# Patch filter of a four-layer image kernel: ScalarE forms the first of nine taps, TensorE convolves five of eight rows

### What does this kernel compute?

```python
y = jnp.einsum('oc,bchw->bohw', w_in, x)                      # 48 -> 288 channels
f = jnp.fft.rfft2(yp) * fft_mask[None]                        # 8 x 8 patches
yp = jnp.fft.irfft2(f, s=(P, P))
...
y = lax.conv_general_dilated(y, w_dw, window_strides=(1, 1), padding=((1, 1), (1, 1)), ..., feature_group_count=C2)
x1, x2 = jnp.split(y, 2, axis=1)
g = jax.nn.gelu(x1, approximate=False) * x2
return jnp.einsum('oc,bchw->bohw', w_out, g)
```

### Which lines change?

TensorE takes five rows of each group's slab_a in place of six, and VectorE three in place of two. The first of the nine taps on VectorE's rows (a plain product with a weight) is formed by ScalarE, at the end of the second half of the group's own transform; VectorE begins with the second tap. TensorE's nine taps are spread otherwise: one each behind the second and the fourth mixing product of each half.

```diff
+LATER = TAPS - 1
-PE_ROWS = 6
+PE_ROWS = 5
-TAPS_BESIDE = ((range(0, 2), range(2, 4)), (range(0), range(4, TAPS)))
+TAPS_BESIDE = ((range(0, 2), range(2, 3), range(3, 4), range(4, 5)), (range(5, 6), range(6, 7), range(7, 8), range(8, TAPS)))
...
                     nc.tensor.matmul(ps_y[:, t % 2, 0:MIX], spec[:, t, :], w_in[:, :], start=True,
                                      stop=True).then_inc(mixed, 1)
+                    if conv and t % 2:
+                        depthwise(r - 1, 1 - ph, TAPS_BESIDE[hf][2 + t // 2])
...
+            def first_taps(r, ph):
+
+                act.wait_ge(placed, r * PLACES + PLACES)
+                act.wait_ge(halo, r * HALOS + HALOS)
+                wait_past(act, gated, 2 * (r - 1))
+                for first, acc, slab, w, row0, nrow in ((first_c, acc_c, slab_c, dwc, 0, HALF),
+                                                        (first_a, acc_a, slab_a, dwa, PE_ROWS, PATCH - PE_ROWS),
+                                                        (first_b, acc_b, slab_b, dwb, 0, PATCH)):
+                    nc.scalar.activation(acc[:, ph, 0:nrow, :], slab[:, ph, row0:row0 + nrow, 0:W], ACT.Copy,
+                                         scale=w[:, 0:1]).then_inc(first, 1)
...
                 if hf == 1:
                     join(r, ph)
+                    first_taps(r, ph)
...
-            def tap(sem, acc, slab, w, k, t, ph, row0, nrow):
-
-                if t > 0:
-                    dve.wait_ge(sem, k * TAPS + t)
+            def tap(sem, first, acc, slab, w, k, t, ph, row0, nrow):
+
+                if t == 1:
+                    dve.wait_ge(first, k + 1)
+                else:
+                    dve.wait_ge(sem, k * LATER + t - 1)
                 src = slab[:, ph, row0 + t // 3:row0 + t // 3 + nrow, t % 3:t % 3 + W]
                 out = acc[:, ph, 0:nrow, :]
-                if t == 0:
-                    ins = nc.vector.tensor_scalar(out, src, w[:, t:t + 1], None, ALU.mult)
-                else:
-                    ins = nc.vector.scalar_tensor_tensor(out=out, in0=src, scalar=w[:, t:t + 1], in1=out,
-                                                         op0=ALU.mult, op1=ALU.add)
-                ins.then_inc(sem, 1)
...
+                nc.vector.scalar_tensor_tensor(out=out, in0=src, scalar=w[:, t:t + 1], in1=out, op0=ALU.mult,
+                                               op1=ALU.add).then_inc(sem, 1)
...
             def iteration(r, ph, out=True):
                 k, kph = r - 1, 1 - ph
-                for t in range(2):
-                    taps(k, kph, t)
+                taps(k, kph, 1)
                 if out:
                     gates(r - 2, ph)
                 tap_c_rows(k, kph, 2)
```

More of the change, by code:

```diff
@@ L810, in patch_filter_layer @@
                                "inverted", "placed", "halo"))
-        conv_a, tap_a, tap_b, tap_c, gelu_a, gelu_c, gated, product, added, counted = (
-            n.sem(s) for s in ("conv_a", "tap_a", "tap_b", "tap_c", "gelu_a", "gelu_c", "gated", "product", "added",
+        conv_a, tap_a, tap_b, tap_c, first_a, first_b, first_c, gelu_a, gelu_c, gated, product, added, counted = (
+            n.sem(s) for s in ("conv_a", "tap_a", "tap_b", "tap_c", "first_a", "first_b", "first_c", "gelu_a", "gelu_c", "gated", "product", "added",
                                "counted"))
@@ L979, in convolved @@
                 wait_past(act, conv_a, k + 1)
-                wait_past(act, tap_a, (k + 1) * TAPS)
+                wait_past(act, tap_a, (k + 1) * LATER)
             def halos(r, ph):
@@ L986, in halos @@
                 nc.scalar.copy(slab_a[:, ph, 0:2, :], slab_a[:, 1 - ph, SLAB - 2:SLAB, :]).then_inc(halo, 1)
-                wait_past(act, tap_b, (r - 1) * TAPS)
+                wait_past(act, tap_b, (r - 1) * LATER)
                 nc.scalar.copy(slab_b[:, ph, 0:2, :], slab_b[:, 1 - ph, SLAB - 2:SLAB, :]).then_inc(halo, 1)
-                wait_past(act, tap_c, (r - 1) * TAPS)
+                wait_past(act, tap_c, (r - 1) * LATER)
                 nc.scalar.copy(slab_c[upper, ph, 0:2, :], slab_c[lower, 1 - ph, HALF:HALF + 2, :]).then_inc(halo, 1)
@@ L1018, in gelus_dve @@
             def gelus_dve(k, ph):
-                act.wait_ge(tap_a, k * TAPS + TAPS)
+                act.wait_ge(tap_a, k * LATER + LATER)
                 wait_past(act, product, k)
@@ L1025, in gelus_c @@
             def gelus_c(k, ph, bases=(0, 64), ncol=BLK):
-                act.wait_ge(tap_c, k * TAPS + TAPS)
+                act.wait_ge(tap_c, k * LATER + LATER)
                 wait_past(act, product, k)
@@ L1085, in _, with tap_c_rows @@
         def _(dve):
-            def tap(sem, acc, slab, w, k, t, ph, row0, nrow):
-                if t > 0:
-                    dve.wait_ge(sem, k * TAPS + t)
+            def tap(sem, first, acc, slab, w, k, t, ph, row0, nrow):
[3 more added lines that the diff above has]
+                    dve.wait_ge(sem, k * LATER + t - 1)
                 src = slab[:, ph, row0 + t // 3:row0 + t // 3 + nrow, t % 3:t % 3 + W]
                 out = acc[:, ph, 0:nrow, :]
-                if t == 0:
-                    ins = nc.vector.tensor_scalar(out, src, w[:, t:t + 1], None, ALU.mult)
-                else:
-                    ins = nc.vector.scalar_tensor_tensor(out=out, in0=src, scalar=w[:, t:t + 1], in1=out,
-                                                         op0=ALU.mult, op1=ALU.add)
-                ins.then_inc(sem, 1)
[L1099 to L1105, removed]
+                nc.vector.scalar_tensor_tensor(out=out, in0=src, scalar=w[:, t:t + 1], in1=out, op0=ALU.mult,
+                                               op1=ALU.add).then_inc(sem, 1)
+            def tap_c_rows(k, ph, t):
+                tap(tap_c, first_c, acc_c, slab_c, dwc, k, t, ph, 0, HALF)
             def tap_a_rows(k, ph, t):
-                if t == 0:
-                    wait_past(dve, gelu_a, GELUS * (k - 1))
-                tap(tap_a, acc_a, slab_a, dwa, k, t, ph, PE_ROWS, PATCH - PE_ROWS)
+                tap(tap_a, first_a, acc_a, slab_a, dwa, k, t, ph, PE_ROWS, PATCH - PE_ROWS)
             def tap_b_rows(k, ph, t):
-                tap(tap_b, acc_b, slab_b, dwb, k, t, ph, 0, PATCH)
+                tap(tap_b, first_b, acc_b, slab_b, dwb, k, t, ph, 0, PATCH)
             def taps(k, ph, t):
@@ L1121, in gates @@
                 dve.wait_ge(gelu_a, GELUS * k + (GELUS if ncol > BLK else 1))
-                dve.wait_ge(tap_b, k * TAPS + TAPS)
+                dve.wait_ge(tap_b, k * LATER + LATER)
                 nc.vector.tensor_tensor(gate_a[:, 0:ncol], gate_a[:, 0:ncol],
@@ L1125, in gates @@
                 dve.wait_ge(gelu_c, 2 * k + (2 if ncol > BLK else 1))
-                dve.wait_ge(tap_c, k * TAPS + TAPS)
+                dve.wait_ge(tap_c, k * LATER + LATER)
                 m = min(ncol, BLK)
@@ L1185, in _ @@
                     iteration(i * 2 + ph, ph)
-            for t in range(TAPS):
+            for t in range(1, TAPS):
                 taps(NPR - 1, 1, t)
@@ L1197, in _ @@
             dve.wait_ge(made, 4 + TAPS)
-            for t in range(TAPS):
-                tap(tap_b, acc_b, slab_b, dwb, NPR, t, 0, 0, 1)
-                tap(tap_c, acc_c, slab_c, dwc, NPR, t, 0, 0, 1)
+            for first, acc, slab, w in ((first_b, acc_b, slab_b, dwb), (first_c, acc_c, slab_c, dwc)):
+                nc.vector.tensor_scalar(acc[:, 0, 0:1, :], slab[:, 0, 0:1, 0:W], w[:, 0:1], None, ALU.mult).then_inc(first, 1)
+            for t in range(1, TAPS):
+                tap(tap_b, first_b, acc_b, slab_b, dwb, NPR, t, 0, 0, 1)
+                tap(tap_c, first_c, acc_c, slab_c, dwc, NPR, t, 0, 0, 1)
             gates(NPR, 0, W)
```

### Where does the old version spend its time?

The page is one execution under the profiler, slowest core; times in us unless marked ns, Lnnn a source line. Parts: engine busy times, 40 slices in busy tenths (PEclk is TensorE's granted clock), DMA queues, the critical chain, the costliest instruction groups (busy, mean ns, idle before and its releaser), DMA issues. The chain is left out here.

```text
span 7452.3 us, 170062 instructions
## 1 busy us (share of the span) xinstructions
PE 6165.9 (83%) x69312; PEld 2678.7 (36%) x69312; DVE 6842.9 (92%) x6229; ACT 5237.6 (70%) x5318; POOL 3428.3 (46%) x1801
## 2 busy tenths in 40 slices
PE   6899999999999999899768888888888888866330
PEld 3333333333333333366323333333333333333220
DVE  7799999999999999899789999999999999986776
ACT  3388888888888888633468888888888888842000
POOL 2000000000000000000169999999999999974777
PEclk9899999999999999999889999999999999987665
DMA  2200000000000000000110000000000000022333
GB/s 42 61 8 8 8 11 8 8 8 8 8 8 11 8 8 8 4 6 6 34 48 6 6 6 6 6 6 6 6 6 6 6 6 6 6 57 74 83 84 81
DMA packets 130880, 146.51 MB, mean 20 GB/s; under 512 B 52524, under 2 KB 111692, under 8 KB 129244
## 3 DMA queue, kind: packets, MB, share of 16 engines
q1 hardware_dynamic: 104160, 82.28, 4.1%
q0 software_dynamic: 24576, 50.36, 2.6%
q10 hardware_dynamic: 1440, 3.75, 0.3%
HBM read 98.55 MB, written 37.75 MB: 18 GB/s over the span
## 5 line engine op out<-in xcount | busy, mean ns | idle before, releaser
L1790 POOL TENSOR_TENSOR k_image<-k_image,s_b 128x1024 f32<-128x1024 f32 x1152 | 2701.0, 2355 | 118.4 <-ACT k_image L1703 83.7
L710 ACT ACTIVATE att_prob<-att_scores,a_bound,a_temp 128x1024 f32<-128x1024 f32 x2048 | 2354.7, 1201 | 422.3 <-PE att_scores L653 422.3
L721 DVE TENSOR_TENSOR att_prob_lo<-att_prob 128x1024 f16<-128x1024 f32 x2048 | 2428.9, 1237 | 139.2 <-ACT att_prob L710 122.7
L638 POOL TENSOR_TENSOR k_image<-k_image,att_rden 48x512 f32 x32 | 67.7, 2116 | 2989.4 <-DVE att_rden L733 2989.4
L1703 ACT COPY k_image<-h_du 128x1024 f32<-128x1024 f32 x1152 | 1166.1, 1012 | 322.9 <-PE h_du L1637 322.5
L1753 DVE TENSOR_TENSOR_SCAN h_state_odd<-h_keep,k_image 128x1024 f32<-128x1024 f32 x576 | 1373.9, 2494 | 0.4 <-ACT h_keep L1709 0.3
L653 PE MATMUL att_scores<-att_queries,att_keys 32*128 32x512 f16 (+1 forms) x20480 | 1294.5, 378 | 21.2 <-DMA att_queries<-qk_halves 18.6
L1709 ACT ACTIVATE h_keep<-h_keep,h_decay 128x1024 f32<-128x1024 f32 x1152 | 1256.7, 1091 | 75.6 <-PE h_keep L1626 52.0
L670 PE MATMUL att_sums<-att_prob,a_values 128*64 128x512 bf16 x8192 | 1125.4, 395 | 0.0
L1626 PE MATMUL h_keep<-h_rows,h_spread 128*128 128x512 bf16 x2304 | 700.0, 386 | 510.5 <-DVE h_state_odd L1753 262.9
L1637 PE MATMUL h_du<-h_rows,h_spread 128*128 128x512 bf16 x2304 | 701.8, 386 | 35.5 <-DMA h_rows<-parts 33.2
(11 more groups left out here) (295 smaller groups left out, 7014.1 us busy)
## 6 DMA issues: line engine op xcount, KB each, us to landing
y_rows<-h_y_sb SPq DMA_DIRECT2D x1024, 3.0 KB
att_queries<-qk_halves SPq DMA_DIRECT2D x124, 128.0 KB, 2.2
parts<-t_part SPq DMA_DIRECT2D x48, 192.0 KB, 2.5
h_rows<-parts SPq DMA_DIRECT2D x128, 72.0 KB
b_shared<-cells,b_index POOLq DMA_INDIRECT x512, 2.6
qk_halves<-qkv_hi SPq DMA_DIRECT2D x128, 48.0 KB, 1.6
cells<-b_shared SPq DMA_DIRECT2D x4, 1536.0 KB, 5.3
att_keys<-qk_halves SPq DMA_DIRECT2D x32, 128.0 KB, 2.4
```

Of the source, the lines that this page charges most:

```text
L710: nc.scalar.activation(prob[:, u % RING, :], scores[:, u % SLOTS_S, :], ACT.Exp, bias=bound[:, 0:1], scale=temp[:, 0:1]).then_inc(prob_rea ...
L721: nc.vector.tensor_tensor(prob_lo[:, u % RING, :], prob[:, u % RING, :], prob_hi[:, u % RING, :], ALU.subtract).then_inc(low_ready, 1)
L1790: nc.gpsimd.tensor_tensor(drive[k % 3], du_sb[k % 3], b[:, c * CH:(c + 1) * CH], ALU.mult).then_inc(drive_ready, 1)
```

### How fast was the old version?

| | |
|---|---|
| runs | 7455.96, 7456.32, 7459.39 us |
| the profiled execution's own time | 7454.56 us |
| its span | 7452.3 us, 170062 instructions |
| VectorE busy | 6842.9 us (92%) |
| TensorE busy | 6165.9 us (83%) |
| ScalarE busy | 5237.6 us (70%) |
| 3190 to 3370 us (180 us of the patch filter) | TensorE 171.42, VectorE 172.11, ScalarE 66.24 us busy; granted clock 1.00 |

### What was predicted before the run?

VectorE was taken to set the pace in the patch filter. Savings, the third row, waits for ScalarE, longer taps and a later third product summed to +1.0 us per group, +14 us over 14 groups: 7470 us, range 7452 to 7484.

### What happened to the run time?

New time over old: 1.0051, so slower.

The changed kernel takes 7495.79 us (median of 8 runs, 7491.88 to 7499.56) against 7456.81 us of the kernel before (8 runs): a ratio of 1.0051, 95% interval 1.004 to 1.0062. It is slower by 39 us. The profiled execution took 7488.75 us, with a span of 7486.5 us against 7452.3. The first store of the third layer starts at 3897.49 us instead of 3862.57, so all of that difference (34.9 us) arose before the scan of layer three, in and right behind the patch filter.

What follows compares the result with a forecast made beforehand.

Steps and rivals of the forecast that it cites:

- TensorE, nearly as full, waits for VectorE at the same place, so what it sheds is worth little: Steady part of the patch filter: VectorE sets the pace, so taking work off TensorE gains little; no size given.
- VectorE sheds 1.3 us of first products and takes 1.07 us for the third row in eight taps: VectorE, per group of eight rows: about 1.3 us leaves, 1.07 us comes; that alone is -0.25 us.
- ScalarE's three products last 2.1 us: ScalarE, before the copy opening the next group: products of about 0.6, 0.5 and 1.0 us, 2.1 together.
- VectorE waits about 1.0 us for ScalarE: Before the first products, the last of them and the gates: VectorE arrives near 3414.7, small-block GELUs end near 3415.7.
- The tap between the mixing products makes the third of the first half 0.2 us later: First half of a group: a TensorE tap between mixing products delays the third product by about 0.2 us.
- The sum of +1.0 us per group: Patch filter, all terms together: each group +1.0 us, over 14 groups +14 us.
- The way to the other side: ScalarE's chain is shorter than its rows suggest, no wait arises, and -0.25 us times 15 gives 7452 us.

### Why was the prediction wrong?

The kernel became 39 us slower where 14 us was forecast, outside the range of 7452 to 7484 us. The main causes are two of like size, and both come from where TensorE's taps now stand and how few rows it has: its clock fell after idle gaps that the change opened, and the tap behind the last mixing product delays ScalarE. The measure is the length of 13 groups of eight image rows in VectorE's timeline, from one gate of the small block to the next. They grew from 371.13 to 399.61 us (28.5 us), and the runs give this account, each step on top of the one before it:

- The clock: +11.4 us. With extra products filling TensorE's gap of 2.90 us in the second half of a group, and all else of the change kept, the 13 groups took 388.21 us.
- The tap behind the fourth mixing product of the second half: +11.9 us. With that tap moved behind the second product, and the gap filled, they took 376.28 us, and VectorE no longer waited for ScalarE.
- The rest of the new order: +5.9 us. With the old order and the gap filled they took 370.34 us. The tap between the products of the first half makes VectorE wait 0.97 us for the third product, where it waited 0.49.
- ScalarE's first products and the five rows together: -0.8 us. ScalarE's products alone, put into the kernel before, gained 8.9 us over the 13 groups (7449.31 us, ratio 0.9985); the third row on VectorE takes 8.1 us back.

These costs do not belong to the order of the taps by itself. The new order alone, in the kernel before, made a group only 0.3 us longer as long as the clock stayed full (28.9 against 28.58 us), and the third product was waited for 0.49 us as before. Beside ScalarE's added products and the five rows the same order costs 1.4 us per group at full clock. The timelines show where the slack went. ScalarE copies the spectrum for the first half's mixing products 2.6 us before VectorE's gate of the small block in the kernel before, and at the time of that gate in every kernel with its added products, with six rows too. So in the changed kernel these products start 0.7 us after the gate, where they started 0.1 us before it, and a tap between them makes the third late. Neither the new order with ScalarE's products and six rows, nor the new order with five rows and without them, was run.

The step that failed was the sentence "TensorE, nearly as full, waits for VectorE at the same place, so what it sheds is worth little". It was worth less than nothing. Before the change TensorE's longest gap in a group was 1.07 to 1.08 us, and its granted clock stayed at 1.00. Now it has one of six rows less to do, and taps that filled the stretch ahead of the second half's mixing products stand elsewhere, so it idles 2.90 us there. In every second group it came back at 0.50 (1.2 GHz), the third and fourth mixing products ran at the lower level, and as VectorE needs the masks next, the group lasted 31.57 us against 29.87. With gaps of 1.99 us (old order, five rows) it fell in 8 of 13 groups, with 1.81 us (new order alone, six rows) in every group from the seventh on. From 3200 to 3500 us it stayed at 1.00 in every run whose longest gap was 1.08 us or less. The Trainium skill, TensorE: Matmul & The Clock Gate, section "HAM oscillation — how this bites in real kernels", describes this pattern, a loop whose waits let the array fall back to the lower clock again and again, with waits of about 3 to 5 us for a DMA. This trace agrees on the pattern, 2.40 us against 1.29 for the same products; but here the wait was for VectorE, gaps of 2.90, 1.99 and 1.81 us were enough, and the clock did not fall at every one of them.

Point by point:

- VectorE sheds 1.3 us of first products and takes 1.07 us for the third row in eight taps: right. The three-row tap takes 613 ns, as estimated from the 480 ns of two rows and the 747 of four, and the products shed filled 1.32 us by their starts.
- ScalarE's three products last 2.1 us: right in total; they start at 3399.22 and the next copy at 3401.39, 2.17 us later. The 723 ns for 512 elements is longer than the 628 of the GELU of the same length. The Trainium skill, ScalarE: Activation LUTs, section "What ACT_TABLE_LOAD costs", says that each per-partition pointer operand adds about 93 ns, and the scale is one here; this trace has 95 ns more.
- VectorE waits about 1.0 us for ScalarE, from its three products and the delayed tap together: 0.26 and 0.40 us are listed at full clock, plus the overlap lost (a gate followed after 1.22 us where it had been 1.14). The mechanism was right, and it takes both parts: with ScalarE's products alone the kernel was faster (one wait for ScalarE per group, of 0.18 to 0.25 us), and with the last tap moved inside no wait for ScalarE was left.
- The tap between the mixing products makes the third of the first half 0.2 us later: 0.48, as the products ahead of it start late too, behind ScalarE's copy.
- The sum of +1.0 us per group: +1.29 at full clock. What was left out, 1.70 us in every second group, is what took the time out of the range: with the gap filled, and with it the clock held, the kernel took 7474.24 us.
- The way to the other side, that no wait for ScalarE arises and the time is 7452 us, did not happen in the change as a whole.

What stays open: the traces account for 14.3 us that the extra products gave back (11.4 over the 13 groups and 2.9 in the stretch behind them), but the ratios of the medians differ by 0.32%, about 24 us, with intervals of 0.1% on each side. Why the same gap of 2.90 us lowers the clock in one group and not in the next was not tried. About 6.4 us more of the difference to the kernel before lie ahead of the first and behind the last of the 14 gates; the 2.9 us are part of them (the stretch from the last of these gates to the next was 48.95 us, 46.10 with the extra products and 44.36 before).

### What carries over to other kernels?

Work taken off TensorE where it is not the limit can still cost time: look at the longest idle stretch that is left in each turn of the loop and at the granted clock in windows of a few microseconds, as a page in 40 slices hides it. When an in-order engine feeds two others, move its filler work only into its own waits. Put behind the last product that others wait for, it delays what follows, and where that has no slack the delay is paid nearly in full: a tap of about 1.1 us cost 0.9 us per group here (11.9 us over 13), while the whole new order cost 0.3 us per group in the kernel whose ScalarE had slack. And time the parts of a change one by one, then together: here ScalarE's products alone were a gain, and the order that cost 0.3 us alone cost 1.4 beside the rest of the change.

### What did the runs show of the hardware?

After gaps as short as 1.8 to 2.0 us, one in each group of about 28 to 30 us, the granted clock fell to half in part or all of the groups; TensorE was busy 84 to 94% of the time by its records, some of which are missing. In the five kernels with no gap above 1.08 us it stayed at 1.00 from 3200 to 3560 us. Four products whose results nobody uses, 1.9 us of TensorE's time, made the kernel faster (ratio 1.0019 in place of 1.0051). A ScalarE product with a per-partition scale took 723 ns for 512 elements, and a GELU of the same length without one 628.
